# Attention and mixture of experts in one kernel: 59 expert tiles in place of 60, attention outputs kept by token, V projection in two banks, first expert weights split ahead, final norm in eighths

## What was changed

- The tile count is rounded to nothing: 59 tiles, the last one alone in buffer 0.
- The attention output `o_all` lies by token, with V's bias added when V is staged on GpSimd, so that the joining pass is gone; GpSimd's constants come first after attention; `wo` and the gate weights are loaded during the last attention group.
- The eight first V jobs alternate between banks 7 and 5, ahead of the pipeline, and V's weights are split earlier.
- The up weights of tiles 0 and 1 and the down weights of tile 0 are split before tile 0 starts; the down weights of tile 0 are loaded before the scatter's end.
- The final norm goes in 8 parts; ScalarE scales three of each four row tiles, VectorE the fourth; GpSimd none.

```diff
 NTILE = (TOP * B * S + E * (ST - 1)) // ST
-NTILE += NTILE % 2
+LAST = NTILE // 2
+assert NTILE % 2
...
-    o_all = sb("o_all", [P, NG, TPB, GW])
+    o_all = sb("o_all", [P, B, TPB, D])
...
 SyncE
+                    for dst, src in ((wo_sb, w_o), (wg_sb, w_gate)):
+                        sp.dma_start(dst[:], src).then_inc(s_nconst, 16)
...
-            sp.wait_ge(s_Oev, NQC * NG)
-            for dst, src in ((wo_sb, w_o), (wg_sb, w_gate)):
-                sp.dma_start(dst, src).then_inc(s_nconst, 16)
...
             up(experts[1], 1)
+            down(experts[0], 0)
             sp.wait_ge(s_scat, 16 * NT * TOP)
...
             for i in range(2):
                 rows(starts[i], i)
-            down(experts[0], 0)
...
 GpSimd
-                        nc.gpsimd.tensor_copy(vw[:, n % 2, :, :, 0:HD],
-                                              o_all[:, n].rearrange("p t (h d) -> p t h d", h=HPG)).then_inc(s_vw, 1)
+                        bias = bv_sb[:, n % GPB * GW:(n % GPB + 1) * GW].rearrange("p (h d) -> p h d", h=HPG)
+                        nc.gpsimd.tensor_tensor(vw[:, n % 2, :, :, 0:HD], o_all[:, n // GPB, :, n % GPB * GW:(n % GPB + 1) * GW].rearrange("p t (h d) -> p t h d", h=HPG),
+                                                bias.unsqueeze(1).to_broadcast([P, TPB, HPG, HD]), ALU.add).then_inc(s_vw, 1)
...
             pool.wait_ge(s_Oev, NQC * NG)
-            for n in range(NT):
-                b, t = n // TPB, n % TPB
-                nc.gpsimd.tensor_tensor(xrow[:, n, 0:D].rearrange("p (g c) -> p g c", g=GPB), o_all[:, GPB * b:GPB * (b + 1), t, :],
-                                        bv_sb[:, :].rearrange("p (g c) -> p g c", g=GPB), ALU.add).then_inc(s_rowc, 1)
-                if n == BT - 1:
-                    constants()
+            constants()
...
 TensorE
+            for n in range(8):
+                if n >= 2:
+                    pe.wait_ge(s_Vev, n - 1)
+                for i in range(4):
+                    tile, dc = 2 * n + i // DC, i % DC
+                    c, t = tile // NQ, tile % NQ
+                    if i == 0:
+                        if n == 0:
+                            pe.wait_ge(s_wvlo, 1)
+                        pe.wait_ge(s_xlo, c + 1)
+                        if n == 1:
+                            pe.wait_ge(s_firstev, CPB + 1)
+                    for a, b in PAIRS:
+                        last = nc.tensor.matmul(banks[(7, 5)[n % 2]][:, tile % 2 * D:(tile % 2 + 1) * D], xr[:, c, a, dc, t * P:(t + 1) * P],
+                                                wv_r[:, b, dc], start=(dc + a + b == 0), stop=(dc == DC - 1 and a == 1))
+                last.then_inc(s_V, 1)
...
-                    pe.wait_ge(s_rowc, n + 1)
...
-                        last = nc.tensor.transpose(banks[n % 2][:, c * P:(c + 1) * P], xrow[:, n, c * P:(c + 1) * P], identf[:, :])
+                        last = nc.tensor.transpose(banks[n % 2][:, c * P:(c + 1) * P],
+                                                   o_all[:, n // TPB, n % TPB, c * P:(c + 1) * P], identf[:, :])
...
 ScalarE (VectorE's low parts likewise)
+            for slot in range(2):
+                for k in range(WPART):
+                    up_high(0, slot, k)
             for k in range(WPART):
-                up_high(0, 0, k)
-            tile(0, 0, True)
+                down_high(0, 0, k)
+            tile(0, 0, True, True)
             tile(0, 1, True)
...
+            def scaled(i):
+                act.wait_ge(s_nb, i + 1)
+                for n in range(i * q, (i + 1) * q):
+                    if n % OWN != OWN - 1:
+                        nc.scalar.activation(x1[:, n, :], x1[:, n, :], ACT.Identity, bias=shift2[:, n:n + 1],
+                                             scale=rstd2[:, n:n + 1]).then_inc(s_fina, 1)
+
+            for i in range(ENDS):
                 act.wait_ge(s_cstep, i + 1)
                 nc.scalar.activation(rstd2[:, i * q:(i + 1) * q], rstd2[:, i * q:(i + 1) * q], ACT.Sqrt).then_inc(s_sqrt2, 1)
+                if i:
+                    scaled(i - 1)
+            scaled(ENDS - 1)
...
 VectorE, finish(i)
-                for n in range(i * q, (i + 1) * q):
-                    if n % POOL_SHARE:
-                        nc.vector.tensor_scalar(x1[:, n, :], x1[:, n, :], mv2[:, n, 0:1], rstd2[:, n:n + 1], ALU.subtract, ALU.mult).then_inc(s_fin, 1)
+                nc.vector.scalar_tensor_tensor(out=shift2[:, part], in0=mv2[:, part, 0], scalar=-1.0, in1=rstd2[:, part],
+                                               op0=ALU.mult, op1=ALU.mult).then_inc(s_nb, 1)
+                n = (i + 1) * q - 1
+                nc.vector.tensor_scalar(x1[:, n, :], x1[:, n, :], mv2[:, n, 0:1], rstd2[:, n:n + 1], ALU.subtract, ALU.mult).then_inc(s_fin, 1)
```

More of the change, by code:

```diff
@@ L92, in program @@
     wsw_raw = nc.alloc_sbuf_tensor_at("wsw_raw", [P, DC, P], f32, offset=kq_at + 6 * 4 * S + 4 * (GPB * DC * P + DC * D))
+    wv_at = -(-nc.sbuf_base // 32) * 32
     wv_r = sb("wv_r", [P, 2, DC, D], f32r)
+    wo_sb = nc.alloc_sbuf_tensor_at("wo_sb", [P, DC, D], f32, offset=wv_at)
+    wg_sb = nc.alloc_sbuf_tensor_at("wg_sb", [P, DC, E], f32, offset=wv_at + 4 * DC * D)
     bqk_sb = sb("bqk_sb", [P, GPB + 1])
@@ L125, in program @@
     xrow = carve(free, NT, XW)
-    wo_sb, wg_sb = carve(free, DC, D), carve(free, DC, E)
     rowT = carve(free, 2, DC, P)
@@ L154, in program @@
     stat2 = sb("stat2", [P, NT // 4, 6])
+    shift2 = sb("shift2", [P, NT])
     w_raw = v_all[:, :, :, :].rearrange("p g t c -> p (g t c)").rearrange("p (s n) -> p s n", s=2)
@@ L219, in program @@
     LEAD = 44
-    s_rowc, s_bo = sem("heads_joined"), sem("output_bias_added")
+    s_bo = sem("output_bias_added")
     s_pos, s_tail = sem("block_routed"), sem("tail_zeroed")
@@ L240, in program @@
     s_ldbu, s_ldbd = ([sem(f"{s}_{w}_bias_loaded") for s in ("even", "odd")] for w in ("up", "down"))
-    s_seed, s_acc, s_cstep, s_recip2 = sem("acc_seeded"), [sem(f"acc_loaded_{i}") for i in range(4)], sem("final_step"), sem("final_inverted")
-    s_stat2, s_finp = sem("final_stats"), sem("final_by_pool")
+    s_seed, s_acc, s_cstep, s_recip2 = sem("acc_seeded"), [sem(f"acc_loaded_{i}") for i in range(8)], sem("final_step"), sem("final_inverted")
+    s_stat2, s_fina, s_nb = sem("final_stats"), sem("final_by_scalar"), sem("final_shift")
     s_aggr2, s_sqrt2, s_fin, s_out = sem("final_moments"), sem("final_roots"), sem("final"), sem("out_written")
@@ L272, in program @@
             put(SLOTS * (n // CPB) + (8, 20, 40, 52)[n % CPB] + i, ("A", n, i, i == 2))
-    HEAD = LEAD + 32
-    V_AT = [-HEAD + 4 * k for k in range(8)] + [SLOTS * (GPB - 1) + k for k in (12, 16, 28, 32, 44, 48, 57, 61)]
+    V_AT = [SLOTS * (GPB - 1) + k for k in (12, 16, 28, 32, 44, 48, 57, 61)]
     for n, at_slot in enumerate(V_AT):
         for i in range(4):
-            put(at_slot + i, ("V", n, i, i == 3))
+            put(at_slot + i, ("V", 8 + n, i, i == 3))
     BEFORE = {}
-    last_job = None
+    last_job = ("V", 7)
     for slot in sorted(MISC):
@@ L306, in program @@
         POOL_AT.setdefault(SLOTS * (gn - 1) + 102 if gn else -8, []).append(("V", gn))
-    POOL_SHARE = 8
+    ENDS = 8
+    OWN = 4
     CONSTS = 11
@@ L360, in _ @@
                     sp.wait_ge(s_hld[c % 2], 64)
+                    sp.wait_ge(s_krow[0], 2)
                     read_halves(sp, 0, c)
@@ L492, in _ @@
             ahead(0, 1)
-            with sp.Fori(1, NTILE // 2 - 1) as it:
+            with sp.Fori(1, LAST - 1) as it:
                 ahead(it, 0)
                 ahead(it, 1)
+            ahead(LAST - 1, 0)
             e = expert(NTILE - 1)
             sp.wait_ge(s_y, STT * (NTILE - 2))
-            bias_down(e, 1)
+            bias_down(e, 0)
             for slot in range(2):
[L501 to L509, removed]
+                sp.wait_ge(s_st[slot], 16 * STT * ((NTILE + 1 - slot) // 2))
+            q = NT // ENDS
+            for i in range(ENDS):
+                sp.dma_start(x1[:, i * q:(i + 1) * q, :], acc[0:B * S].rearrange("(q n p) d -> q p n d", q=ENDS, p=P)[i]).then_inc(s_acc[i], 16)
+            for i in range(ENDS):
+                sp.wait_ge(s_fin, i + 1)
+                sp.wait_ge(s_fina, (q - 1) * (i + 1))
+                sp.dma_start(out.rearrange("(q n p) d -> q p n d", q=ENDS, p=P)[i], x1[:, i * q:(i + 1) * q, :]).then_inc(s_out, 16)
+            sp.wait_ge(s_out, 16 * ENDS)
         @blk.gpsimd
@@ L521, in _ @@
             pool.wait_ge(s_ones, 1)
+            for e in range(2):
+                nc.gpsimd.memset(kq[TILE * e + 32:TILE * e + 64, 0, 1].bitcast(f32), 1.0).then_inc(s_krow[0], 1)
+            pool.wait_ge(s_krow[0], 2)
             pool.wait_ge(s_wqkhi, 1)
@@ L622, in add @@
                                                  compute_op=ALU.add).then_inc(s_st[slot], 16)
-            for it in range(NTILE // 2):
+            for it in range(LAST):
                 add(it, 0)
                 add(it, 1)
```

(90 more changed lines are left out.)

4 lines of the change are left out of this document (2 added, 2 removed).

## The program it belongs to

```python
# x: (2, 2048, 256) float32; 16 heads of 16; 12 experts of 256 -> 1024 -> 256; 3 experts per token
q, k, v = proj(wq, bq), proj(wk, bk), proj(wv, bv)      # x @ w.T + b, by heads
q = q * cos + rotate_half(q) * sin
k = k * cos + rotate_half(k) * sin
attn = softmax(einsum('bhqd,bhkd->bhqk', q, k) / sqrt(HD))
out = einsum('bhqk,bhkd->bhqd', attn, v)                # heads joined: (b, s, 256)
x = layernorm(x + out @ wo.T + bo)

topw, sel = top_k(einsum('bsd,de->bse', x, Wg), 3)
cw = softmax(topw) placed at sel, zero elsewhere        # (b, s, 12)
h = gelu(einsum('bsd,edh->ebsh', x, Wup) + bup)         # exact gelu
y = einsum('ebsh,ehd->ebsd', h, Wdown) + bdown
x = layernorm(x + einsum('bse,ebsd->bsd', cw, y))
```

## Baseline

| what | value |
|---|---|
| time, median of 3 runs | 2469.54 us (2462.46 to 2485.71) |
| profiled execution, its own time / its span | 2467.15 us / 2465.4 us |
| TensorE busy | 2288.5 us, 93% |
| VectorE busy | 2054.1 us, 83% |
| ScalarE busy | 1728.9 us, 70% |
| GpSimd busy | 543.0 us, 22% |
| TensorE busy in 60 to 120 us, granted clock | 49.99 of 60 us, 0.61 |
| TensorE busy in 200 to 1600 us, granted clock | 1371.21 of 1400 us, 0.98 |
| TensorE busy in 1600 to 1660 us, granted clock | 28.51 of 60 us, 0.61 |
| TensorE busy in 1660 to 1700 us, DMA share | 7.25 of 40 us, 0.88 |
| TensorE busy in 1830 to 2400 us, granted clock | 570.00 of 570 us, 1.00 |
| read-back of `acc` starts / end of the span | 2429.29 us / 2465.4 us |

### Its profile

One profiled execution on the slowest core, in us unless ns is written; L12 is line 12 of the kernel. 1 busy time (PEld: TensorE's weight loads), 2 busy tenths in 40 slices (PEclk: granted clock), 3 DMA queues, 4 the chain that ended last, 5 costly groups with the idle time before them and its releaser, 6 DMA issues.

```text
span 2465.4 us, 51719 instructions
## 1 busy us (share of the span) xinstructions
PE 2288.5 (93%) x19228; PEld 1383.3 (56%) x19228; DVE 2054.1 (83%) x3106; ACT 1728.9 (70%) x2430; POOL 543.0 (22%) x499
## 2 busy tenths in 40 slices
PE   6899999999999999999999997844999999999992
PEld 3333333333443333333333333734999999999992
DVE  7889889889879889889889972754889898898995
ACT  2377777777767777777777786314888788888871
POOL 1120120122110120110110024573222222222222
PEclk8699999999999999999999999666999999999996
DMA  7041130130130130230221000245455544555325
GB/s 220 5 104 32 31 97 14 40 108 27 42 96 3 40 99 1 57 83 2 70 70 44 28 2 5 103 147 186 125 127 168 146 122 125 156 126 161 54 50 151
DMA packets 123880, 201.23 MB, mean 82 GB/s; under 512 B 20048, under 2 KB 79952, under 8 KB 117584
## 3 DMA queue, kind: packets, MB, share of 16 engines
q1 hardware_dynamic: 100944, 168.80, 23.4%
q0 software_dynamic: 21888, 28.72, 6.1%
q10 hardware_dynamic: 896, 1.57, 0.3%
HBM read 191.46 MB, written 74.42 MB: 108 GB/s over the span
## 4 chain that ended last, share of the span: by engine, by line
PE 87%; DVE 4%; POOL 3%; issue 2%; ACT 2%; DMA 1%; ACTq 0%; SPq 0%; POOLq 0%; DVEq 0%
PE bank L702 23%; PE wide L682 17%; PE bank L838 14%; PE wide L857 14%; PE wide L667 12%; POOL slots L609 3%; PE bank L731 2%; DVE mpart L1075 2%; PE bank L745 1%; PE wide L823 1%; ACT probs L953 1%; PE bank L721 1%; DVE stat L1340 0%; DVE v_all L1328 0%; PE wide L771 0%
## 5 line engine op out<-in xcount | busy, mean ns | idle before, releaser
L1075 DVE TENSOR_REDUCE mpart<-wide 128x2 f32<-128x1024 f32 x1024 | 1244.0, 1225 | 169.0 <-PE wide L667 153.5
L953 ACT ACTIVATE probs<-wide 128x1024 f32<-128x1024 f32 x1024 | 1048.5, 1025 | 326.8 <-PE wide L682 320.8
L702 PE MATMUL bank<-probs,vw 128*20 128x256 f32 x8192 | 646.0, 387 | 4.0 <-ACT part L944 0.6
L682 PE MATMUL wide<-kq 50*128 50x512 f32 x2048 | 515.0, 499 | 0.8 <-DVE mpart L1075 0.8
L667 PE MATMUL wide<-kq 48*128 48x512 f32 x2048 | 471.1, 457 | 19.8 <-DVE mpart L1075 18.7
L682 PEld LDWEIGHTS wide<-kq 50*128 50x128 f32 x2048 | 191.4, 184 | 408.8 <-issue 258.1
L857 PE MATMUL wide<-x_r,w_r 128*128 128x256 f32 x2880 | 402.3, 286 | 6.4 <-DVE w_r L1232 4.9
L838 PE MATMUL bank<-w_r,h_r 128*128 128x256 f32 x2880 | 384.3, 283 | 1.1 <-DVE free L1280 1.1
L857 PEld LDWEIGHTS wide<-x_r,w_r 128*128 128x128 f32 x2880 | 369.8, 194 | 7.0 <-issue 5.1
L838 PEld LDWEIGHTS bank<-w_r,h_r 128*128 128x128 f32 x2880 | 362.6, 192 | 1.3 <-DVE free L1280 1.3
L1013 ACT ACTIVATE free<-wide,bup_sb 128x256 f32<-128x256 f32 x480 | 246.5, 514 | 132.2 <-PE wide L857 130.2
(11 more groups left out here) (155 smaller groups left out, 1294.4 us busy)
## 6 DMA issues: line engine op xcount, KB each, us to landing
v_all<-w_exp SPq DMA_DIRECT2D x120, 1024.0 KB
halves<-hl SPq DMA_DIRECT2D x64, 512.0 KB, 3.8
kq<-halves SPq DMA_DIRECT2D x120, 192.0 KB, 4.2
free<-slots SPq DMA_DIRECT2D x60, 264.0 KB, 3.1
bdn_sb<-b_exp SPq DMA_DIRECT2D x60, 128.0 KB, 2.1
swapped<-plain SPq DMA_DIRECT2D x56, 128.0 KB, 2.3
v_all<-x SPq DMA_DIRECT2D x4, 1024.0 KB, 10.8
acc<-free SPq DMA_DIRECT2D x4, 1024.0 KB, 4.8
```

Of the source, the lines that this page charges most:

```text
L682: last = nc.tensor.matmul(dst[:, e * QC:(e + 1) * QC], kq[rows, g % 2, 1, kt // NQ, pr, kt % NQ * P:(kt % NQ + 1) * P], kq[rows, g % 2, 0, ...
L702: last = nc.tensor.matmul(banks[6][32 * h:32 * h + VW, cols], vw[:, g % 2, kt, h, :], probs[:, step % 2, h, cols], start=(kt == 0 and half ...
L953: nc.scalar.activation(probs[:, step % 2, 2 * pr:2 * pr + 2, :], wide[PLACE["P2", slot] % 3][:, :].rearrange("p (e c) -> p e c", e=2), ACT ...
L1075: nc.vector.tensor_reduce(mpart[:, bn % 2, :, pr, t, kc], wide[PLACE["P1", n] % 3][:, :].rearrange("p (e c) -> p e c", e=2), X, ALU.max).t ...
```

## A guess before measuring

TensorE was taken to bound the expert stage. Gains of 12.0 + 3.5 + 9.5 + 6 + 4 = 35 us, less 1 for the load, gave 34 us and a forecast of 2436 us, range 2424 to 2450.

## Timing with the edit

The edit saved 1.6% of the run time.

The changed kernel took 2430.15 us (median of 5 runs, 2427.7 to 2442.99) against 2469.54 us before (5 runs by now, 2462.46 to 2499.62): ratio 0.9836, 95% interval 0.9805 to 0.9868, 39.4 us less by the medians. Timed again it took 2427.59 us against 2471.78 us (0.9844, 0.9799 to 0.989).

The account below looks back on a forecast made before the run.

Parts of the forecast that it names:

- One tile less: Expert stage: TensorE bounds it at 11.96 us per tile, so removing the sixtieth tile takes 12.0 us off the path.
- First weights split ahead: Start of expert stage: weight splitting holds the first tile; with splits done while the scatter still runs, 3.5 us gained.
- The down weights loaded during the scatter: Before the expert stage: the down weights now load during the scatter, costing less than 1 us.
- The junction: Between attention and experts: without joins VectorE's hold (7.6 us), first-join wait and late weight load (about 2) go: 9.5 us.
- The head: Kernel start: two banks overlap eight V jobs, 20.7 us to about 14 of matmul; reductions start earlier, 6 us gained.
- The final norm: Read-back to end, 36.1 us: eighths shorten first load and last store, ScalarE takes most scalings; 4 us gained.
- The strongest way to the other side: Constants and splits hit the hold: junction loses 20 us, end transfers cost 10, head gains nothing; about 2484 us.

## Afterwards

### Why the prediction was right, and where its steps were not

The time, 2430.15 us, lies within the range of 2424 to 2450, 6 us under the 2436 forecast; the gain was 39.4 us for a forecast of 34. The main cause of the outcome is the sum of three stretches: the expert stage (14.8 to 16.0 us), of which the dropped tile alone gives 13.2; the junction between attention and the scatter (11.7 to 14.2 us), where a VectorE operation of 0.17 us had been held for 7.62 us by GpSimd; and the final norm (6.6 to 6.8 us). These make 34.5 and 35.6 us of the 39.4. The head gave about 5 in the mean, but one execution differs from the next by up to 25 us there through the clock, so it is in part luck that the total comes this near to the parts. The nearness of the forecast is in part luck too: several of its terms were off, some too small and one too large.

- **One tile less, forecast 12.0 us: right.** With the tile dropped alone the expert stage was 13.2 us shorter, and the kernel took 0.9941 of its time before (0.9916 to 0.9966).
- **First weights split ahead, forecast 3.5 us: mis-sized.** From the first to the second tile's up products 3.7 us were gained, as forecast. Another 2.0 came in the second tile, whose first run of 24 matmuls takes 3.14 us in place of 5.10: before, TensorE had idled 4.9 us ahead of it and ran it mostly at a granted clock of 0.50; now it idles 0.6 us, and the clock is 1.00. The term measured 5.7 us.
- **The down weights loaded during the scatter, forecast under 1 us: mis-sized.** The last scatter's transfer, which the experts wait for, took 5.2 to 6.3 us in the five traces with the full change in this place, and 2.44, 2.45 and 4.08 us in the three with the old order; from its start to the first up product 10.8 to 12.0 us pass in the five (10.8 and 11.8 in the two of the changed kernel), and 8.2, 8.2 and 9.6 in the three. Against the kernel before that is 2.6 to 3.6 us back. The traces fit this cause: over the first 4 us of that transfer the core's DMA engines were busy throughout and then 0.79 of the time in the kernel after (1.01 and 0.79 in stretches of 2 us), and 0.39 and 0.16 in the kernel before; in the old-order trace with 4.08 us they were busy 0.97 and 0.21. But the load was not moved alone, and the old order varies too, so that it is the cause is argued, not shown.
- **The junction, forecast 9.5 us: the direction right, one step wrong.** The prediction took the hold to follow from the joins, GpSimd's 32 additions that put the heads together: joins on GpSimd, VectorE waits until they end. With the joins kept and only the output weights loaded earlier, the hold was gone and the junction 11.0 us shorter. With 32 unused additions put back into the changed kernel the operation took 13.08 us; with the additions moved 0.25 us by one zeroing more, it took 0.42. GpSimd's run makes a long hold possible; whether it comes went with the operation's place within one addition of 0.683 us in all five traces with such a run (held at 0.89, 0.90 and 0.98 of one, let in at about 0.1 and at 0.53). Most of these places were met in one execution only, and the two runs with unused additions were made on different chips, so the place as the cause is well supported, not proven. The kernel before had met the bad place, in both traces that kept its joins and its late load (7.62 and 7.58 us). Dropping the joins takes the risk away; the early load, by luck of the place, would have brought nearly all of the junction's gain by itself. The parts' gains do not add up: the early load alone gave 11.0 us, the additions taken away 11.2 to 13.7, both together 11.7 to 14.2. The late load put back into the changed kernel cost 3.2 and 5.7 us against its two traces; the forecast had about 2 for it and the wait for the first join. That the constants would end ahead of the operation held: by 10 us.
- **The head, forecast 6 us: near in sum, by other steps.** The prediction had two banks bring eight V jobs from 20.7 us to about 14. From the first V matmul to the first score the four traces with the new head take 17.1 to 19.4 us, since TensorE waits 2.7 to 3.7 us for ScalarE after the sixth job and does the seventh at the lower clock (2.19 to 2.93 us); the old head took 20.2, 25.2 and 25.4. The rest is an earlier start of the V jobs, at about 16.0 us in place of 18.8. Traces with the old head reach the first score at 38.9, 44.0 and 44.4 us, those with the new one as it is at 33.2, 34.8, 35.0 and 35.6: 7.8 us less in the mean. The trace that the prediction read was a lucky one for the clock; with 59 tiles alone, five of the eight V jobs took 2.93 us each, at the lower clock, not 1.70. GpSimd's two fills then took 2.8 us back by the same kind of hold, which the prediction did not see: a conversion on VectorE that takes 0.43 us alone took 3.67, and with the fills moved behind it 3.2 us came back. To the first exponential score 5.0 us remain (94.6 to 89.6 in the mean).
- **The final norm, forecast 4 us: mis-sized.** It gave 6.6 to 6.8: in the first trace 2.3 by the shorter first load, 4.6 behind it. VectorE kept the statistics, but 28 scalings of 0.37 us became 8 of 0.41, 7.1 us less; of this 4.6 reached the end, so that smaller parts and handshakes cost some 2.5 us (an estimate by the difference).
- **The strongest way to the other side**, constants and splits meeting VectorE and the scatter through the hold: not seen. From the first to the last scatter 123.7 us passed before and 123.7 and 123.2 after.

The Trainium skill, "SBUF — State Buffer", section "SBUF: two separate sides", says that GpSimd and a VectorE operation in a 2-port mode take a shared port pair as an exclusive lock, and that whichever comes second is blocked for the whole instruction of the other. The trace agrees for the key buffer's fill (3.67 us, to the end of the second fill) and for the small operation where it was let in (0.69 us, to the end of the addition that was running). Where it was blocked over 11 and over 19 further additions in a row, the runs go beyond one instruction, and the measurement decides.

### What to carry to other kernels

An operation that takes 0.17 us beside an idle GpSimd and 7.62 us beside a busy one is a hold: it waits inside its own duration. The row to look for is the other engine's that ends with it; count how many of that engine's instructions it spans, and move one of them by a fraction of its length before building on the explanation. A gain that hangs on such a place can come from any part of a change, so take the parts one by one before adding them up. Where two executions of one program differ by 15 us at one stretch, as here by the clock's rise, compare the other stretches between fixed events of the trace, not by spans.

### What had not been expected of the hardware

- VectorE's SBUF-to-SBUF operation on 128x8 elements was passed over at the end of 11 (before) and 19 additions in a row by a GpSimd that ran without a pause, and let in at the first border when it asked 0.25 us earlier within an addition (one run of each kind with 19, on two chips). Beside the same additions VectorE's statistics (0.42 us) and its additions with a PSUM input (0.42 us) ran at their usual times.
- TensorE, 10.00 of 10 us busy, stood at the lower clock for under 10 us in one execution and for about 60 in another (at 0.50 from 100 to 160 us in the run with the shifted additions, 1448.4 us from the first exponential score to the end of attention, against 1423.4 in the run with the additions not shifted). It had waited on VectorE ahead of this in all of them; no run here shows what sets the moment of the rise.
